# Sorting 161 of 391 columns of edge records with one-hot products on TensorE, beside GpSimd's indirect scatter of the other 230

## What was changed

Of the 391 columns, the first 230 are scattered by GpSimd as before, ahead of ReadSlots. The other 161 are placed by the new stage SortColumns: for every column PE adds five products of 128 by 128 with 128 by 440 in fp16 (other node, node, and the weight's bits in three pieces) in five PSUM banks, with one-hots and two scaled one-hots from DVE and three from ACT. ReadSlots adds the two parts together. The last layer's records need `edge_slots` whole, so the 161 columns are saved to DRAM and scattered by GpSimd later (LateScatter, 80 and 81 columns, in the background), around the aggregation of the second convolution. Degrees compares eight columns with one DVE instruction for each of its two one-hots, in two buffers.

```diff
--- before.py
+++ after.py
@@ -49,6 +49,8 @@
 SPILL = CHUNKS + 1
 SCATTER_STEP = 23
 SCATTER_PARTS = (12, 11)
+BY_DMA = 10 * SCATTER_STEP
+BY_PE = PER_ROW - BY_DMA
 BLOCK = 32
 BLOCKS = 15
 RECORD = D + 2
@@ -483,15 +485,18 @@
             return room[:, n[0] - size:n[0]]
 
         self.low_i, self.high_i = part(PER_ROW).bitcast(I32), part(PER_ROW).bitcast(I32)
...
+        self.each, self.columns = 8, TILES + 1
+        self.of_low = [part(self.each * P // 2).bitcast(F16).rearrange("p (k d) -> p k d", d=P) for _ in range(2)]
+        self.of_high = [part(self.each * self.columns // 2).bitcast(F16).rearrange("p (k d) -> p k d", d=self.columns)
+                        for _ in range(2)]
         self.iota16 = part(P // 2).bitcast(F16)
+        self.groups = [(j, min(j + self.each, PER_ROW)) for j in range(0, PER_ROW, self.each)]
         self.onehot_ready = c.counter("degree_onehots_ready")
-        self.o0 = self.onehot_ready.reserve(PER_ROW)
+        self.o0 = self.onehot_ready.reserve(len(self.groups))
         self.counted = c.counter("degrees_counted")
-        self.n0 = self.counted.reserve(PER_ROW)
+        self.n0 = self.counted.reserve(len(self.groups))
 
     def vector(self, dve):
         c, v = self.c, self.c.v
@@ -504,25 +509,163 @@
         v.mark(dve.tensor_copy(self.low, self.low_i))
         v.mark(dve.tensor_tensor(self.high, self.high_i, self.pad, ALU.add))
         v.wait(dve)
-        for j in range(PER_ROW):
-            k = j % self.slots
-            if j >= self.slots:
-
-                dve.wait_ge(self.counted.sem, self.n0 + j - self.slots + 1)
-            dve.tensor_scalar(self.of_low[:, k, :], self.iota16, self.low[:, j:j + 1], None, ALU.is_equal)
-            dve.tensor_scalar(self.of_high[:, k, :], self.iota16[:, 0:self.columns], self.high[:, j:j + 1], None,
-                              ALU.is_equal).then_inc(self.onehot_ready.sem, 1)
-        dve.wait_ge(self.counted.sem, self.n0 + PER_ROW)
+        for g, (lo, hi) in enumerate(self.groups):
+            n = hi - lo
+            if g >= 2:
+
+                dve.wait_ge(self.counted.sem, self.n0 + g - 1)
+            dve.tensor_tensor(self.of_low[g % 2][:, 0:n, :], along(self.iota16, n), over(self.low[:, lo:hi], P),
+                              ALU.is_equal)
+            dve.tensor_tensor(self.of_high[g % 2][:, 0:n, :], along(self.iota16[:, 0:self.columns], n),
+                              over(self.high[:, lo:hi], self.columns), ALU.is_equal).then_inc(self.onehot_ready.sem, 1)
+        dve.wait_ge(self.counted.sem, self.n0 + len(self.groups))
         v.mark(dve.tensor_copy(c.dinv[:, :], c.bank[0][:, 0:TILES]))
         v.wait(dve)
 
     def tensor(self, pe):
         c = self.c
-        for j in range(PER_ROW):
-            k = j % self.slots
-            pe.wait_ge(self.onehot_ready.sem, self.o0 + j + 1)
-            pe.matmul(c.bank[0][:, 0:self.columns], self.of_low[:, k, :], self.of_high[:, k, :],
-                      start=j == 0, stop=j == PER_ROW - 1).then_inc(self.counted.sem, 1)
+        for g, (lo, hi) in enumerate(self.groups):
+            pe.wait_ge(self.onehot_ready.sem, self.o0 + g + 1)
+            for j in range(lo, hi):
+                ins = pe.matmul(c.bank[0][:, 0:self.columns], self.of_low[g % 2][:, j - lo, :],
+                                self.of_high[g % 2][:, j - lo, :], start=j == 0, stop=j == PER_ROW - 1)
+            ins.then_inc(self.counted.sem, 1)
+
+
+class SortColumns(Stage):
+
+
+    def __init__(self, c, plan, room):
+        self.c, self.plan = c, plan
+        n = [0]
+
+        def part(size):
+            n[0] += size
+            return room[:, n[0] - size:n[0]]
+
+        self.planes = 5
+        self.of_rest = range(2, 5)
+        self.bits = [part(BY_PE).bitcast(I32) for _ in range(3)]
+        self.values = [part(BY_PE) for _ in range(self.planes)]
+        self.ring = 6
+        self.of_low = [part(P // 2).bitcast(F16) for _ in range(self.ring)]
+        self.of_chunk = [part(CHUNKS // 2).bitcast(F16) for _ in range(self.ring)]
+        self.scaled = [[part(P // 2).bitcast(F16) for _ in range(self.planes)] for _ in range(self.ring)]
...
+
+    def sync(self, sp):
+        c, plan = self.c, self.plan
+        sp.dma_start(self.saved[:, 0:4 * BY_PE], plan.rec[:, 4 * BY_DMA:4 * PER_ROW]).then_inc(c.store.sem, 16)
+        sp.dma_start(self.saved[:, 4 * BY_PE:5 * BY_PE].bitcast(I32), plan.slot_i[:, BY_DMA:PER_ROW]
+                     ).then_inc(c.store.sem, 16)
+        sp.wait_ge(c.store.sem, self.s0 + 32)
+
+    def vector(self, dve):
+        c, v, plan = self.c, self.c.v, self.plan
+        rec = plan.rec.rearrange("p (j r) -> p j r", r=4)[:, BY_DMA:PER_ROW, :]
+        weight = rec[:, :, 2].bitcast(I32)
+        v.mark(dve.tensor_copy(self.iota16, c.iota[:, 0:CHUNKS]))
+        v.mark(dve.tensor_scalar(self.values[0], rec[:, :, 0].bitcast(I32), -self.middle, None, ALU.add))
+        v.mark(dve.tensor_scalar(self.values[1], rec[:, :, 1], 1.0, None, ALU.add))
+        v.mark(dve.tensor_scalar(self.bits[0], weight, 2047, None, ALU.bitwise_and))
+        v.mark(dve.tensor_scalar(self.bits[1], weight, 11, None, ALU.arith_shift_right))
+        v.mark(dve.tensor_scalar(self.bits[2], weight, 22, None, ALU.arith_shift_right))
+        v.wait(dve)
+        v.mark(dve.tensor_scalar(self.bits[1], self.bits[1], 2047, None, ALU.bitwise_and))
+        v.mark(dve.tensor_scalar(self.bits[2], self.bits[2], 1023, None, ALU.bitwise_and))
+        v.wait(dve)
+        for k in range(3):
+            v.mark(dve.tensor_copy(self.values[2 + k], self.bits[k]))
+        v.wait(dve)
+        for j in range(BY_PE):
+            k, at = j % self.ring, BY_DMA + j
+            if j >= self.ring:
+
+                dve.wait_ge(self.used.sem, self.u0 + j - self.ring + 1)
+            low, chunk = plan.position[:, at:at + 1], plan.high[:, at:at + 1]
+            dve.tensor_scalar(self.of_low[k], self.iota16[:, 0:P], low, None, ALU.is_equal).then_inc(self.ready.sem, 1)
+            dve.tensor_scalar(self.of_chunk[k], self.iota16, chunk, None, ALU.is_equal)
+            for n in range(2):
+                ins = dve.tensor_scalar(self.scaled[k][n], self.iota16[:, 0:P], low, self.values[n][:, j:j + 1],
+                                        ALU.is_equal, ALU.mult)
+            ins.then_inc(self.ready.sem, 1)
+        dve.wait_ge(self.used.sem, self.u0 + BY_PE)
+        sums = [c.bank[3 + n][:, 0:CHUNKS] for n in range(self.planes)]
+        v.mark(dve.tensor_copy(plan.node, sums[1]))
+        v.mark(dve.tensor_scalar(self.filled, sums[1], 1.0, self.middle, ALU.min, ALU.mult))
+        for k in range(3):
...
+
+    def scalar(self, act):
+        for j in range(BY_PE):
+            k = j % self.ring
+            act.wait_ge(self.ready.sem, self.r0 + 2 * j + 1)
+            for n in self.of_rest:
+                ins = act.activation(self.scaled[k][n], self.of_low[k], ACT.Copy, scale=self.values[n][:, j:j + 1])
+            ins.then_inc(self.scaled_ready.sem, 1)
+
+    def tensor(self, pe):
+        c = self.c
+        for j in range(BY_PE):
+            k = j % self.ring
+            pe.wait_ge(self.ready.sem, self.r0 + 2 * j + 2)
+            for n in range(self.planes):
+                if n == self.of_rest[0]:
+                    pe.wait_ge(self.scaled_ready.sem, self.v0 + j + 1)
+                ins = pe.matmul(c.bank[3 + n][:, 0:CHUNKS], self.scaled[k][n], self.of_chunk[k],
+                                start=j == 0, stop=j == BY_PE - 1)
+            ins.then_inc(self.used.sem, 1)
+
+
+class LateScatter(Stage):
+
+
+    background = True
+
+    def __init__(self, c, plan, sort, lo, hi):
+        self.c, self.plan, self.sort, self.lo, self.hi = c, plan, sort, lo, hi
+        n = hi - lo
+        self.rec, self.to = c.edge_node[:, 0:4 * n], c.edge_node[:, 4 * n:5 * n].bitcast(I32)
+        self.loaded = c.counter("late_records_loaded")
+        self.l0 = self.loaded.reserve(32)
+        self.scattered = c.counter("rows_scattered0", 0)
+        self.s0 = self.scattered.reserve(16 * n)
+
+    def sync(self, sp):
+        saved = self.sort.saved
+        sp.dma_start(self.rec, saved[:, 4 * self.lo:4 * self.hi]).then_inc(self.loaded.sem, 16)
+        sp.dma_start(self.to, saved[:, 4 * BY_PE + self.lo:4 * BY_PE + self.hi].bitcast(I32)
+                     ).then_inc(self.loaded.sem, 16)
+
+    def gpsimd(self, pool):
+        target = self.plan.slots.rearrange("p (c r) -> (p c) r", r=4)
+        pool.wait_ge(self.loaded.sem, self.l0 + 32)
+        n = self.hi - self.lo
+        for k in range(n):
+            pool.indirect_dma_start(target, bass.IndirectOffsetOnAxis(ap=self.to[:, k:k + 1], axis=0),
+                                    self.rec[:, 4 * k:4 * k + 4], None).then_inc(self.scattered.sem, 16)
+        pool.wait_ge(self.scattered.sem, self.s0 + 16 * n)
 
 
 class Scatter(Stage):
@@ -538,7 +681,7 @@
         self.ring = [c.arena[:, at:at + 4 * a], c.arena[:, at + 4 * a:at + 4 * (a + b)]]
```

(54 more changed lines are left out.)

## The computation

```python
def _L0_gnn_ref(x, W, edge_vals, edge_row, edge_col):
    h = x @ W.T
    msgs = edge_vals[:, None] * h[edge_col]
    out = jax.ops.segment_sum(msgs, edge_row, num_segments=N_NODES)
    return out
...
edge_index = jnp.stack([src, dst])
x = x + _L0_gnn_ref(_layernorm(x, axis=-1), L0_gnn_W, edge_weight, src, dst)
x = x + _L0_ffn_ref(_layernorm(x, axis=-1)[None], ...)[0]
x = x + _L1_gnn_ref(_layernorm(x, axis=-1), L1_gnn_W, L1_gnn_gamma, L1_gnn_beta, src, dst, edge_weight1)
...
x = x + _L2_gnn_ref(_layernorm(x, axis=-1), edge_index, ...)      # uses the degree of every node
...
agg = jnp.zeros_like(x).at[dst].set(x[src])                       # the last layer: the last edge of each node wins
```

## Where the time went without the edit

| | us |
|---|---|
| timed runs, median of 3 (lowest to highest) | 4351.27 (4346.43 to 4353.14) |
| the profiled execution's own time | 4353.85 |
| its span in the profile | 4351.8 |
| PE busy in the span | 2832.8 |
| DVE busy | 2046.7 |
| POOL busy | 1342.8 |
| ACT busy | 879.7 |

### Its profile

The page is one execution under the profiler, slowest core; times in us unless marked ns, Lnnn a source line. Parts: engine busy times, 40 slices in busy tenths (PEclk is TensorE's granted clock), DMA queues, the critical chain, the costliest instruction groups (busy, mean ns, idle before and its releaser), DMA issues.

```text
span 4351.8 us, 52573 instructions
## 1 busy us (share of the span) xinstructions
PE 2832.8 (65%) x14024; PEld 2066.0 (47%) x14024; DVE 2046.7 (47%) x5316; ACT 879.7 (20%) x2295; POOL 1342.8 (31%) x1435
## 2 busy tenths in 40 slices
PE   0152005888886298693775989999979536936364
PEld 0122002444444197573774744466757336925253
DVE  7981005777775233406676432344465641243323
ACT  0001002233332032203441033410031012311121
POOL 0577776777761422000000100000101453221432
PEclk9997557999996599895787999999999758967588
DMA  0431003444453265470014600077717325641156
GB/s 14 45 59 33 2 2 101 159 157 159 158 153 66 100 206 191 167 239 4 20 43 160 210 3 0 0 237 220 241 43 255 117 78 175 206 154 41 55 167 200
DMA packets 287488, 504.80 MB, mean 116 GB/s; under 512 B 64046, under 2 KB 161110, under 8 KB 287286
## 3 DMA queue, kind: packets, MB, share of 16 engines
q1 hardware_dynamic: 235590, 398.37, 29.3%
q0 software_dynamic: 51696, 103.76, 8.3%
HBM read 401.03 MB, written 100.96 MB: 115 GB/s over the span
## 4 chain that ended last, share of the span: by engine, by line
PE 59%; POOL 12%; DVE 10%; issue 8%; DMA 5%; ACT 2%; POOLq 1%; SPq 1%; ACTq 1%; DVEq 1%
PE psum L873 17%; PE psum L1173 10%; POOL edge_slots L562 8%; PE psum L692 7%; PE psum L701 6%; PE psum L2318 5%; PE psum L2329 5%; PE psum L1986 3%; POOL rows_by_slot L2205 3%; DMA arena<-rows_by_slot 3%; PE psum L1163 2%; DVE big_b L420 1%; POOLq L214 1%; PE psum L2306 1%; PE psum L961 1%
## 5 line engine op out<-in xcount | busy, mean ns | idle before, releaser
L873 PE MATMUL psum<-big_a_rounded,arena_rounded 128*128 128x512 f32 (+1 forms) x3125 | 764.9, 401 | 93.4 <-DMA arena_rounded<-adjacency 93.4
L873 PEld LDWEIGHTS psum<-big_a_rounded,arena_rounded 128*128 128x128 f32 (+1 forms) x3125 | 576.4, 188 | 241.8 <-issue 98.4
L692 PE MATMUL psum<-big_b 128*128 128x512 f16 x1320 | 370.1, 390 | 324.4 <-DVE big_b L668 323.4
L651 POOL DMA_INDIRECT big_b<-table,edge_row x440 | 452.8, 1029 | 183.5 <-PE psum L701 103.7
L1173 PE MATMUL psum<-w_area,arena 128*128 128x256 f32 (+2 forms) x1400 | 428.4, 443 | 18.6 <-ACT arena L1239 8.6
L562 POOL DMA_INDIRECT edge_slots<-arena x391 | 383.4, 981 | 136.0 <-issue 108.1
L666 DVE TENSOR_SCALAR big_b<-big_b,last_in_chunk 128x1600 f16<-128x1600 f16 x440 | 300.2, 682 | 160.0 <-PE psum L701 125.4
L1173 PEld LDWEIGHTS psum<-w_area,arena 128*128 128x128 f32 x1400 | 285.4, 237 | 137.1 <-issue 98.4
L692 PEld LDWEIGHTS psum<-big_b 128*128 128x128 f16 x1320 | 132.5, 100 | 448.3 <-issue 337.4
L911 POOL TENSOR_TENSOR big_b<-big_b,w_area 128x256 f32<-128x256 f32 (+1 forms) x75 | 56.9, 794 | 870.8 <-ACT w_area L902 870.8
L701 PE MATMUL psum<-big_b 128*128 128x256 f32 x880 | 311.3, 437 | 0.0
(11 more groups left out here) (387 smaller groups left out, 4123.3 us busy)
## 6 DMA issues: line engine op xcount, KB each, us to landing
arena_rounded<-adjacency SPq DMA_DIRECT2D x250, 384.0 KB, 3.8
big_b<-in_L_ffn_W_dram SPq DMA_DIRECT2D x112, 512.0 KB, 3.3
arena_rounded<-adjacency SPq DMA_DIRECT2D x125, 448.0 KB, 4.3
arena_rounded<-adjacency SPq DMA_DIRECT2D x125, 352.0 KB, 3.6
arena<-rows_by_slot SPq DMA_DIRECT2D x168, 129.0 KB, 3.2
adjacency<-big_b SPq DMA_DIRECT2D x25, 800.0 KB
adjacency<-big_b SPq DMA_DIRECT2D x25, 768.0 KB, 3.9
big_a<-outputs_by_token SPq DMA_DIRECT2D x24, 640.0 KB, 9.2
```

Source lines behind the costliest of these rows:

```text
L651: pool.indirect_dma_start(self.rows[:, k % STEP, :], None, c.table, bass.IndirectOffsetOnAxis(ap=c.edge_row[:, k:k + 1], axis=0)).then_inc ...
L692: pe.matmul(region[:, 512 * j:512 * (j + 1)], self.of_src[:, k, :], self.of_dst[:, k, 512 * j:512 * (j + 1)], start=False, stop=False, ski ...
L873: ins = pe.matmul(out, left, self.parts[:, s, :], start=s == 0, stop=last, skip_group_check=True)
```

## A guess before measuring

GpSimd's scatter set the read-back at 683 us; with 230 columns left to it, the chain of sort, Degrees and Project takes over, giving about 508. 4351 - 175 + 5 for late scatters = 4181 us, 8 in 10 between 4145 and 4232.

## Measured

Run time went down by 4.0%.

| | before | with the change |
|---|---|---|
| timed runs, median (lowest to highest) | 4351.88 us (4346.43 to 4353.14) | 4174.82 us (4171.76 to 4180.67) |
| ratio to before, 95% interval | 1 | 0.9597 (0.9580 to 0.9614) |
| span of the profiled execution | 4351.8 us | 4178.9 us |
| PE, DVE, ACT, POOL busy | 2832.8, 2046.7, 879.7, 1342.8 us | 2935.6, 2154.9, 1024.7, 1384.5 us |

The kernel became 177 us faster, although every engine has more to do. The profiled execution was the slowest of the four, so the two spans differ by 172.9 us only.

What follows compares the result with a forecast made beforehand.

Steps and rivals of the forecast that it cites:

- The limit changes hands: Before the read-back: scatter of 230 columns ends at about 457 us, and the chain of sort, Degrees and Project at 502.
- The sort: SortColumns on PE: 1.05 us a column, from a range of 0.92 to 1.2, plus 8 us: 177 us, to 361.
- Degrees in groups of eight: Degrees on DVE after the sort: 49 groups at 1.35 us each, 66 us, ending at 427 us.
- Load, statistics and Project: After Degrees: 75 us as before, to 502 us; a few us of handover put the read-back at about 508.
- Late scatters: GpSimd beside the aggregation's adjacency loads: 161 x 1.3 = 209 us, falling where POOL is idle, given 5 us.
- The rival: Late scatters come onto the path entirely, by a GpSimd wait or delayed adjacency loads: about 4385 us; slower given 0.03.
- a sort at the 1.2 GHz level: SortColumns with five products of 0.37 us a column: 130 us more, still faster, near 4310 us; no separate chance given.
- Sum: Whole kernel: 4351 - 175 + 5 = 4181 us.
- The read-back term: Read-back of the sorted records starts at about 508 instead of 683 us: 175 us saved.

## Looking back

### Why the prediction was right

The cause of the measured 177 us: before, the read-back of the sorted records waited until 683 us for 391 indirect DMAs of GpSimd, 1.36 us each. With 161 of them taken out of the queue, the scatter's last one is issued at 468.7 us, and what ends last is the chain sort on PE, Degrees, Project and 21 weight loads in SyncE's queue, at 498.4 us. All that follows moves forward by these 184.5 us and keeps 172.9 of them in the profiled execution (177 in the medians). The direct evidence: with the sort left out, the read-back comes only 28 us earlier (470.4 us), released by GpSimd; with the old Degrees (one column per compare), the read-back comes 52 us later and the kernel takes 4221.0 us, 46 more; with 253 columns scattered, GpSimd is last again and the read-back comes 7.3 us later; and the new Degrees alone, in the kernel before, gains nothing (4359.1 us against 4350.8).

Point by point:

- **The limit changes hands.** The prediction put the end of the scatter at 457 us and that of the chain of sort, Degrees and Project at 502. Right in kind; the last scatter was issued at 468.7 us, 12 us late; with Degrees' old compares it was issued at 459.3 us, so 9 us of it come from the grouped compares, beside which GpSimd is slower. That was hidden: without the sort, when GpSimd released the read-back, it came 28 us earlier.
- **The sort: said 1.05 us a column and 8 us around it, to 361 us.** It took 0.94 us a column (151.4 us for 161), and Degrees' first compare began at 345.5 us. The term was 16 us too large. The range of 0.92 to 1.2 us mixed two prices of a product: dense at the granted clock of 1.00 (440 columns at 2.4 GHz, 0.18 us), and 0.24 us scaled from the busy time of the 512-column products in the later gathering stage, where they come three at a time between other products (0.81 us for three). In the sort DVE and ACT finished a column's operands 2 to 3 us before PE took them, from a ring of six columns; PE waited 0.7 us in all, and the dense price was the true one: 270 products in 50 us. The forecast took the middle, 1.05, and that was too much.
- **Degrees in groups of eight: said 1.35 us a group, 66 us.** From the first compare to the end it took 70 us, 1.42 us a group. DVE was busy all the time, and PE at the 1.2 GHz level was busy 2.8 of 10 us, so that its slower clock cost nothing: with the new Degrees alone in the kernel before, at a granted clock of 1.00, DVE did the same 15 compares in 10 us. A miss of 4 us, and against the one in the sort.
- **Load, statistics and Project: said 75 us and 6 us of handover.** It was 83 us from 415.6 to 498.4 us. The sum is near, but a step was not named: Project's last copy ended at 481.3 us and its store at 484.9, and the other 13.5 us are the 21 loads for the first experts, which SyncE starts ahead of the read-back. In the kernel before they ran at 376 to 390 us, in the scatter's shade, and came onto the path with the change. No run moved them behind the read-back. With all three terms the read-back started 10 us earlier than the 508 us forecast.
- **Late scatters (the 161 columns that GpSimd writes later): said 5 us.** They stay hidden. The adjacency products and the pooled experts beside them run as before: 176.9 us ahead when they start and 177.2 after. The two loads of their records stand in SyncE's queue in front of the adjacency loads and cost 1.4 us. The rival, that their 209 us would only be moved, had no part in the outcome, nor had a sort at the 1.2 GHz level: the granted clock was 1.00 from 190 to 300 us.
- **Sum: said 4181 us, measured 4174.8.** The read-back term was 10 us too small, and behind it 11.6 us were lost in the profiled execution where 5 were forecast; the median execution lost about 7. That the sum came within 6 us is in part luck, as the sort was priced 16 us too high and Degrees, Project and the losses together too low. The losses are 7.1 us between the first experts and the first aggregation and 4.3 us in the last two expert stages. Without the late scatters 3.9 us were lost in all (185.7 us ahead at the read-back, 181.8 at the end), but apart from the 1.4 us of the two loads the difference lies in stretches where no late scatter runs. What makes the expert stages, which other queues' transfers feed, a few microseconds longer from one kernel to the next was not found.

### What to carry to other kernels

When a serial queue (here one indirect DMA per 1.36 us) sets a stage and other engines stand idle beside it, give them a part of the work in their own form, and size the split by where both ends meet: here one column moved costs 0.94 us on one side and saves 1.36 on the other, and 23 columns turned the order round. Work that was in the queue's shade before (Degrees) then stands on the path and has to be made short as well; alone it was worth nothing. So do small loads that another queue has ahead of the next step (13.5 us here). Price a stream of products by the dense rate if its operands are made several steps ahead and the granted clock is full, not by the busy time of a stage where the products come in short bursts.

### What the runs showed of the hardware

Beside DVE instructions with two tensor inputs in SBUF, GpSimd's indirect DMAs were slower. With the new Degrees alone in the kernel before, one took 1108 ns beside the `tensor_tensor` compares of 128x1024 fp16, in place of 972, and a small copy on GpSimd 737 ns in place of 232. The change's own groups show the contrast inside one kernel, from 190 to 330 us (the sort, where DVE runs `tensor_scalar` with one tensor input) and from 345 to 413 us (Degrees):

```profile
L705 POOL DMA_INDIRECT edge_slots<-arena x103 | 101.5, 985 | 35.8 <-issue 28.7 <-POOL arena L702 7.2
```

```profile
L705 POOL DMA_INDIRECT edge_slots<-arena x44 | 49.3, 1121 | 15.4 <-issue 12.2 <-POOL arena L702 3.2
```

The sort's DVE was as busy, and GpSimd hardly noticed it. Neither the operation nor its size explains this: in the kernel before, from 144 to 183 us, DVE ran `scalar_tensor_tensor` of 128x440 fp32, also with two tensor inputs, PE stood idle, and an indirect DMA took as long:

```profile
L457 DVE SCALAR_TENSOR_TENSOR big_a<-iota_row,big_b,big_a 128x440 f32<-128x440 f32 x48 | 32.5, 677 | 1.7
L562 POOL DMA_INDIRECT edge_slots<-arena x26 | 29.0, 1116 | 9.5 <-issue 7.0 <-POOL arena L559 2.5
```

No run changed the number of inputs alone, so that it is the second input is inferred from these three places. With one DMA every 1.42 us instead of 1.27, 49 groups of compares cost the scatter 8 to 9 us: its last DMA is issued at 468.7 us with the change and at 459.3 us with the old compares in it, which is hidden there; with the new compares alone in the kernel before the read-back came 8.3 us later, and that was on the path.

The Trainium skill, "SBUF — State Buffer", section "Who interferes with whom", says that a DVE instruction with two SBUF inputs contends with GpSimd's reads through an interface that the two share, while one with a single input outside the two-port modes doesn't. The traces agree with the first half (1121 against 985 ns, and 737 against 232 ns for the copy). The second half they can't confirm, since they don't show in which mode the sort's compares ran. The same section infers that descriptor generation isn't held up by `tensor_tensor`; here each indirect DMA took GpSimd 0.14 us longer beside it, so as a whole it is slowed by about 14%, not blocked. Whether the reading of its offsets from SBUF or the making of its descriptors takes longer no run separates.
